# Combine weights of a mixture of experts: spread over the partitions by DMA instead of by a selector matmul

### Which function is being tuned?

```python
logits = xf @ gate_weight.T; scores = sigmoid(logits); sfc = scores + e_score_correction_bias
gmask = top 4 of 8 groups by their largest sfc        # per token
topk_idx = top 6 of where(gmask, sfc, 0)
tw = scores[topk_idx]; tw = 2.5 * tw / (sum(tw) + 1e-20)
combine[token, topk_idx] = tw                          # 1024 tokens x 32 experts
for gu, dn, c in zip(experts_gate_up, experts_down, combine.T):
    routed += c[:, None] * ((silu(xf @ gu[:128].T) * (xf @ gu[128:].T)) @ dn.T)
shared = (silu(xf @ shared_gate_w.T) * (xf @ shared_up_w.T)) @ shared_down_w.T
x = x + routed + shared
```

### Which lines change?

The combine weights stay float32. They are transposed into `combT` (32 experts on 32 partitions). The rows of the first two experts go by DMA from one partition of `combT` to all 128 partitions of `cb`; all rows are written to DRAM (`comb_rows`), and each further expert's row is read from there into all 128 partitions, on the same queue as the expert weights. VectorE reads `cb` from SBUF in place of the PSUM bank. The freed bank gives up two buffers. The shared experts run element by element: (expert 0, element 0), (1, 0), (0, 1), (1, 1). The copies of element 0's output out of PSUM wait for the step before the last only.

```diff
-        sel = sf("sel", [PARTS * NE, NE * P], BF16)
+        cb = sf("cb", [P, 2, B * T], F32)
-        combT = sf("combT", [PARTS * NE, B * T], BF16)
+        combT = sf("combT", [NE, B * T], F32)
+        comb_rows = nc.dram_tensor("comb_rows", (NE, B * T), F32, kind="Internal").ap()
+        SHARED_STEPS = tuple((e, c) for c in range(2) for e in range(SHARED))
@@ SyncE
-            sp.dma_start(sel[:], ins["sel"]).then_inc(gate_in, 16)
+            def load_expert(e, j):
+                sp.wait_ge(wdn_ok, e - 1)
+                sp.dma_start(wf_raw[:, j], ins["wf"][bass.ds(e, 1)].rearrange("o p n -> p (o n)"))\
+                    .then_inc(wf_in[j], 16)
+            def spread_comb(r, j):
+                sp.dma_start(cb[:, j], comb_rows[bass.ds(r, 1)].rearrange("o t -> (o t)").partition_broadcast(P))\
+                    .then_inc(cb_in[j], 16)
             for j in range(2):
                 sp.dma_start(wf_raw[:, j], ins["wf"][j]).then_inc(wf_in[j], 16)
-            with sp.Fori(1, EXPERTS // 2) as i:
+            for j in range(2):
+                load_expert(SHARED + j, j)
+            sp.wait_ge(combT_ok, 1)
+            for j in range(2):
+                sp.dma_start(cb[:, j], combT[j:j + 1].unsqueeze(1).broadcast_to([1, P, B * T])).then_inc(cb_in[j], 16)
+            sp.dma_start(comb_rows, combT[:]).then_inc(comb_out, 16)
+            sp.wait_ge(comb_out, 16)
+            with sp.Fori(2, EXPERTS // 2) as i:
                 for j in range(2):
-                    sp.wait_ge(wdn_ok, i * 2 + j - 1)
-                    sp.dma_start(wf_raw[:, j], ins["wf"][bass.ds(i * 2 + j, 1)].rearrange("o p n -> p (o n)"))\
-                        .then_inc(wf_in[j], 16)
+                    load_expert(i * 2 + j, j)
+                    sp.wait_ge(gc_ok, i * 4 + 2 * j - 6)
+                    spread_comb(i * 2 + j - SHARED, j)
@@ ScalarE, output
-            act.wait_ge(d_ps, 2 * EXPERTS)
-            for r in range(2):
-                act.activation(yT[:, r], banks[:, YF_BANK + r], ACT.Copy).then_inc(yT_a, 1)
+            for c in range(2):
+                act.wait_ge(d_ps, 2 * EXPERTS - 1 + c)
+                act.activation(yT[:, 2 * c], banks[:, YF_BANK + 2 * c], ACT.Copy).then_inc(yT_a, 1)
@@ VectorE
-                dve.tensor_tensor(gc[:, c], banks[:, C_BANK], sg[:, c], ALU.mult).then_inc(gc_ok, 1)
+                dve.tensor_tensor(gc[:, c], cb[:, j, c * 512:(c + 1) * 512], sg[:, c], ALU.mult).then_inc(gc_ok, 1)
@@ TensorE
-                pe.matmul(banks[:, C_BANK], sel[:, bass.ds((e - SHARED) * P, P)], combT[:, c * 512:(c + 1) * 512],
-                          start=True, stop=True).then_inc(c_ps, 1)
-                if not first_step:
-                    pe.wait_ge(hid_ok, n)
-                product(U_BANK, NI).then_inc(u_ps, 1)
+                if not isinstance(n, int) or n >= 2:
+                    pe.wait_ge(hid_ok, n - 1)
+                product(G_BANK + slot, 0).then_inc(g_ps, 1)
+                product(U_BANK + slot, NI).then_inc(u_ps, 1)
+            gate_up_shared(0)
+            gate_up_shared(1)
+            turn3(1)
+            down_shared(0)
+            pe.wait_ge(nTl3_ok, 4)
+            logits(1)
+            pe.wait_ge(lgT_ok, 2)
+            turn_logits()
+            gate_up_shared(2)
+            down_shared(1)
+            gate_up_shared(3)
+            pe.wait_ge(sc_ok, 1)
+            down_shared(2)
+            gate_up(4, 0, 0, SHARED, 0)
             turn_weights()
-            spread_weight(2 * SHARED, 0, SHARED)
+            down_shared(3)
+            pe.wait_ge(combT_ok, 1)
```

More of the change, by code:

```diff
@@ L49 @@
 WEXP = GU + C
-PARTS = 3
 NONE, TAKEN = -1e30, 1e30
@@ L190, in mk_decoder @@
         comb = sf("comb", [P, NT, NE], F32)
-        cres = sf("cres", [P, NT, NE], F32)
-        parts = sf("parts", [P, NT, PARTS, NE], BF16)
-        combT = sf("combT", [PARTS * NE, B * T], BF16)
+        combT = sf("combT", [NE, B * T], F32)
         sg = sf("sg", [P, 2, 512], F32)
@@ L201, in mk_decoder @@
         stage_f.close()
-        YF_BANK, G_BANK, C_BANK, U_BANK = 0, 4, 6, 7
-        L_BANKS = (C_BANK, G_BANK + 1)
+        comb_rows = nc.dram_tensor("comb_rows", (NE, B * T), F32, kind="Internal").ap()
+        YF_BANK, G_BANK, U_BANK = 0, 4, 6
+        L_BANKS = (U_BANK + 1, YF_BANK + 2)
+        N_BANK = YF_BANK + 3
+        CT_BANKS = (G_BANK + 1, U_BANK + 1)
+        SHARED_STEPS = tuple((e, c) for c in range(2) for e in range(SHARED))
         S_BANK, PT_BANK, O_BANK, MISC = 0, 4, 6, 7
@@ L269, in mk_decoder @@
         sc_ok = sem("sc_ok")
-        parts_ok = sem("parts_ok")
+        comb_ok = sem("comb_ok")
         combT_ps = sem("combT_ps")
@@ L277, in mk_decoder @@
         g_ps = sem("g_ps")
-        c_ps = sem("c_ps")
+        comb_out = sem("comb_out")
+        cb_in = [sem("cb_in0"), sem("cb_in1")]
         u_ps = sem("u_ps")
@@ L606, in _, with split_expert @@
             low_part(1, 1, slice(GU, WEXP), 2, wdn_ok)
-            with pool.Fori(1, EXPERTS // 2) as i:
-                for j in range(2):
[L609 to L616, removed]
+            def split_expert(e, j, landed, last_use):
+                pool.wait_ge(wf_in[j], landed)
+                pool.wait_ge(u_ps, last_use)
+                pool.sem_inc(pool_go, 1)
+                split_part(j, e, slice(0, GU), 1, wgu_ok)
+                pool.wait_ge(d_ps, last_use)
+                pool.sem_inc(pool_go, 1)
+                split_part(j, e, slice(GU, WEXP), 2, wdn_ok)
+            for j in range(2):
+                split_expert(SHARED + j, j, 32, SHARED_STEPS.index((j, 1)) + 1)
+            with pool.Fori(2, EXPERTS // 2) as i:
+                for j in range(2):
+                    split_expert(i * 2 + j, j, i * 16 + 16, i * 4 + 2 * j - 2)
         @block.scalar
@@ L866, in _ @@
                 if v == 1:
-                    act.wait_ge(gate_in, 48)
+                    act.wait_ge(gate_in, 32)
                     act.activation(wg_h[:], wg[:], ACT.Copy).then_inc(wg_hi, 1)
@@ L887, in high_h, with copy_logits @@
                 act.activation(hid_h[:, c], hid[:, c], ACT.Copy).then_inc(hh_ok, 1)
+            def copy_logits(c):
+                act.wait_ge(lg_ps, c + 1)
+                act.activation(lgT[:, c * 512:(c + 1) * 512], banks[0:NE, L_BANKS[c]], ACT.Copy).then_inc(lgT_ok, 1)
             root3(1)
-            act.wait_ge(lg_ps, 1)
-            act.activation(lgT[:, 0:512], banks[0:NE, L_BANKS[0]], ACT.Copy).then_inc(lgT_ok, 1)
+            copy_logits(0)
             silu(0, 0)
+            high_h(0, 0)
+            silu(1, 1)
             for k in range(2):
                 high_n(1, k)
-            high_h(0, 0)
-            act.wait_ge(lg_ps, 2)
-            act.activation(lgT[:, 512:], banks[0:NE, L_BANKS[1]], ACT.Copy).then_inc(lgT_ok, 1)
+            high_h(1, 1)
+            copy_logits(1)
             act.wait_ge(lgN_ps, 1)
-            act.activation(sc[:], banks[:, C_BANK, 0:NT * NE].rearrange("p (t e) -> p t e", e=NE), ACT.Sigmoid)\
+            act.activation(sc[:], banks[:, N_BANK, 0:NT * NE].rearrange("p (t e) -> p t e", e=NE), ACT.Sigmoid)\
                 .then_inc(sc_ok, 1)
[L901 to L910, removed]
+            silu(2, 0)
+            high_h(2, 0)
+            silu(3, 1)
+            silu(4, 0)
+            high_h(3, 1)
+            act.wait_ge(combT_ps, 1)
+            act.activation(combT[:].rearrange("p (a n) -> p a n", a=2), banks[0:NE, CT_BANKS[0]:CT_BANKS[1] + 1:2], ACT.Copy)\
+                .then_inc(combT_ok, 1)
             with act.Fori(1, EXPERTS // 2 - 1) as i:
@@ L1259, in _, with weigh_gate, low_hidden @@
             norm3(1)
-            for k in range(2):
-                low_n(1, k)
             base_f = 0
-            def weigh_gate(n, c):
+            def weigh_gate(n, c, j, landed):
                 dve.wait_ge(sg_ok, n + 1)
-                dve.wait_ge(c_ps, n + 1 - 2 * SHARED)
-                dve.tensor_tensor(gc[:, c], banks[:, C_BANK], sg[:, c], ALU.mult).then_inc(gc_ok, 1)
+                if c == 0:
+                    dve.wait_ge(cb_in[j], landed)
+                dve.tensor_tensor(gc[:, c], cb[:, j, c * 512:(c + 1) * 512], sg[:, c], ALU.mult).then_inc(gc_ok, 1)
             def hidden(n, c):
                 dve.wait_ge(u_ps, n + 1)
-                if isinstance(n, int) and n < 2 * SHARED:
+                if isinstance(n, int):
                     dve.wait_ge(sg_ok, n + 1)
-                    dve.tensor_tensor(hid[:, c], banks[:, U_BANK], sg[:, c], ALU.mult).then_inc(hid_ok, 1)
+                    dve.tensor_tensor(hid[:, c], banks[:, U_BANK + c], sg[:, c], ALU.mult).then_inc(hid_ok, 1)
                 else:
                     dve.wait_ge(gc_ok, n + 1 - 2 * SHARED)
-                    dve.tensor_tensor(hid[:, c], banks[:, U_BANK], gc[:, c], ALU.mult).then_inc(hid_ok, 1)
+                    dve.tensor_tensor(hid[:, c], banks[:, U_BANK + c], gc[:, c], ALU.mult).then_inc(hid_ok, 1)
+            def low_hidden(n, c):
```

(84 more changed lines are left out.)

### What does the profiler show before the change?

How to read it: one execution, slowest core, us unless ns; L and a number is a source line. 1 busy time by engine, 2 the same in 40 slices (tenths; PEclk the granted TensorE clock), 3 DMA queues, 4 the chain that set the end, 5 groups by cost and what they waited for, 6 DMA issues and landing times.

```text
span 996.3 us, 16470 instructions
## 1 busy us (share of the span) xinstructions
PE 923.7 (93%) x4996; PEld 737.0 (74%) x4996; DVE 690.2 (69%) x1023; ACT 616.2 (62%) x1156; POOL 344.7 (35%) x423
## 2 busy tenths in 40 slices
PE   3499895899999999999999999888899999999997
PEld 3378784787878877788787777686677777777775
DVE  6457676788888888888888887457655555555554
ACT  2476673899889899898988998644222222222222
POOL 4244341242424323333333222362334344333340
PEclk9699997999999999999999999899999999999999
DMA  4000000000000000000000000200111111111111
GB/s 149 0 2 1 0 0 0 16 18 0 16 1 0 16 0 16 0 16 0 0 0 0 0 0 1 66 4 29 48 33 46 47 47 47 45 34 47 47 32 43
DMA packets 10778, 21.62 MB, mean 22 GB/s; under 512 B 2465, under 2 KB 5153, under 8 KB 10530
## 3 DMA queue, kind: packets, MB, share of 16 engines
q1 hardware_dynamic: 10754, 21.32, 7.1%
HBM read 20.27 MB, written 1.05 MB: 21 GB/s over the span
## 4 chain that ended last, share of the span: by engine, by line
PE 64%; DVE 15%; issue 11%; ACT 8%; POOL 1%; DVEq 0%; ACTq 0%; POOLq 0%
PE banks L1742 8%; PE banks L1740 8%; PE banks L1741 8%; PE banks L1504 6%; DVE nmax L1144 4%; PE banks L1515 3%; DVE pT_l L1150 3%; PE banks L1700 3%; PE banks L1516 3%; PE banks L1701 3%; PE banks L1702 3%; PE banks L1397 3%; PE banks L1494 3%; PE banks L1495 3%; DVE k_st L1139 2%
## 5 line engine op out<-in xcount | busy, mean ns | idle before, releaser
L1150 DVE TENSOR_TENSOR pT_l<-banks,pT_h 128x512 fp32r<-128x512 f32 x256 | 168.1, 686 | 60.1 <-ACT pT_h L764 55.8
L1144 DVE TENSOR_REDUCE nmax<-banks 128x1 f32<-128x1024 f32 x128 | 156.7, 1224 | 9.4 <-PE banks L1495 3.4
L1504 PEld LDWEIGHTS banks<-ident,probs 128*128 128x128 f32 x1024 | 121.3, 140 | 46.4 <-DVE pT_l L1150 22.1
L1504 PE MATMUL banks<-ident,probs 128*128 128x128 f32 x1024 | 149.9, 274 | 5.1 <-DVE pT_l L1150 2.6
L764 ACT ACTIVATE pT_h<-banks 128x512 fp32r<-128x512 f32 x256 | 144.6, 596 | 9.3 <-PE banks L1504 4.9
L758 ACT ACTIVATE probs<-banks,nmax 128x1024 f32<-128x1024 f32 x128 | 142.7, 1114 | 6.3 <-DVE nmax L1144 5.2
L1515 PE MATMUL banks<-pT_h,v_hl 128*128 128x512 f32 x256 | 120.5, 471 | 3.5 <-DVE pT_l L1150 3.3
L1740 PE MATMUL banks<-nT_h,wf_h 128*128 128x512 f32 x272 | 118.8, 437 | 1.6 <-DVE hid L1272 1.6
L887 ACT ACTIVATE hid_h<-hid 128x512 fp32r<-128x512 f32 x68 | 43.0, 632 | 123.6 <-DVE hid L1275 111.9
L534 POOL TENSOR_TENSOR o_all<-o_all,o_low 64x512 f32 (+1 forms) x32 | 41.2, 1288 | 205.8 <-ACT o_low L771 205.8
L1742 PE MATMUL banks<-nT_h,wf_l 128*128 128x512 f32 x272 | 107.5, 395 | 0.0
(11 more groups left out here) (238 smaller groups left out, 1972.5 us busy)
## 6 DMA issues: line engine op xcount, KB each, us to landing
wf_raw<-wf_dram SPq DMA_DIRECT2D x34, 384.0 KB, 3.0
wraw<-wx_dram SPq DMA_DIRECT2D x8, 384.0 KB, 3.1
x_sb<-x_dram SPq DMA_DIRECT2D x2, 512.0 KB, 4.1
ctxT<-ctxT_dram SPq DMA_DIRECT2D x1, 1024.0 KB, 6.9
out_dram<-y_out SPq DMA_DIRECT2D x4, 256.0 KB, 2.5
sel<-sel_dram SPq DMA_DIRECT2D x1, 768.0 KB, 6.2
wqkv<-wqkv_dram SPq DMA_DIRECT2D x1, 384.0 KB, 5.7
wp<-wp_dram SPq DMA_DIRECT2D x1, 256.0 KB, 6.0
```

What stands on the lines that cost most here:

```text
L1144: dve.tensor_reduce(nmax[:, h * QB + q:h * QB + q + 1], banks[:, S_BANK + 2 * (q % 2):S_BANK + 2 * (q % 2) + 2] .rearrange("p a n -> p (a ...
L1150: dve.tensor_tensor(pT_l[:, kb % 4], banks[:, PT_BANK + kb % 2], pT_h[:, kb % 4].bitcast(F32), ALU.subtract).then_inc(pTl_ok, 1)
L1504: mm = pe.transpose(banks[:, PT_BANK + kb % 2, q * P:(q + 1) * P], probs[:, h, q, kb * P:(kb + 1) * P], ident[:])
```

### How long did it take before?

| | |
|---|---|
| median of 3 runs | 996.62 us (994.47 to 997.95) |
| the profiled execution: its time, its span | 998.14 us, 996.3 us |
| busy: TensorE, VectorE, ScalarE, GpSimd | 923.7, 690.2, 616.2, 344.7 us |
| routed stage, 723 to 988 us: TensorE busy | 264.23 of 265.00 us |
| first stage with shared experts, 670 to 706 us: TensorE busy | 31.23 of 36.00 us |
| selector matmuls, 750 to 930 us | 41, mean 392 ns |

### What was expected?

TensorE was taken to bound the kernel where the change acts. Gains of 15 us in routed steps, 1 us from order and 1 us from earlier output copies gave about 979 us; plus 32 us startup delay, 1011 us, range 977 to 1017.

### What happened to the run time?

The kernel now needs 1.5% more time.

The changed kernel takes 1010.66 us (1008.92 to 1012.9, 4 runs) against 996.27 us (994.47 to 997.95, 4 runs) in the same comparison: a ratio of 1.0146, 95% interval 1.0118 to 1.0174. It is slower by 14.4 us. The profiled execution took 1010.11 us and spans 1008.1 us.

A forecast was written before the change was run, and what follows sets the result against it.

The forecast's parts named there:

- TensorE saves 0.24 us in each routed step: Routed steps: dropping the selector's matmul issues frees 0.24 us on the path in each of 64 steps, 15 us.
- A transfer out of one partition takes about 20 us: Start of routed steps: each 512 KB transfer reading one partition 128 times takes 20 us, between bounds of 4 and 45.
- The queue passes the delay on: Behind the two rows: row write and expert 4's weights finish at 48 us, wanted after about 16; costs 32 us.
- The sum of 979 + 32 us: Whole kernel: about 979 us from the gains alone, plus 32 us lost at the routed steps' start, gives 1011 us.
- The new order of the shared steps and the shorter chain of the weights, 1 us: Before the first routed `down`: step 1 fills the second element's wait, but the weights' chain limits the gain to 1 us.
- A slow repeated read of one row in DRAM: Routed steps: row reads from DRAM, needed every 8.3 us, if slow would be worse than the range; no separate chance given.

### Why was the prediction right?

It forecast 1011 us, and 1010.66 us was measured. The mechanism was right: the first rows come late out of one SBUF partition, the queue passes the delay on, and this outweighs what the routed steps gain. That the number came within 0.4 us is luck, since two errors of about 3 us cancelled.

The main cause of the slowdown is the pair of transfers that spread the first two rows out of one SBUF partition each: 18.9 us for 512 KB, on the queue that carries nearly all of the kernel's data (37.45 of 37.73 MB), where TensorE had nothing else to do. The rest of the change gains: with the two rows taken from DRAM like the other thirty and all else as changed, the kernel took 985.83 us, 24.8 us less than the changed one and 1.4% less than before.

- **TensorE saves 0.24 us in each routed step.** Right. The traces show 58 steps in 255.58 us before and in 241.67 us after, 4.407 and 4.167 us a step. VectorE's new multiplication reads both inputs from SBUF, and its mean is 701 ns against 692 before; TensorE does not wait for it, being busy in 249.00 of 249.00 us from 750 to 999 us.
- **A transfer out of one partition takes about 20 us.** The loads over all partitions gave only bounds, 4 and 45 us; 20 was a choice between them that no row supported, and it came close to the measured 18.9 us. VectorE could start on the two rows 21.6 and 40.4 us after the first was issued. With the same transfer reading 128 source partitions it landed in 3.4 us and the kernel took 982.05 us; with half of the bytes in the same 128 reads the distance was 9.2 us. Both give about 28 KB per us out of one partition (524,288 bytes in 18.9 us, 262,144 in 9.2). By the Trainium skill, SBUF — State Buffer, "Door 1: The DMA port swizzle", a partition lies behind one of 16 ports and a port moves about 27 GB/s; the measured rate agrees. Whether the limit is the port, the partition or the repeated reading of the same bytes no run here tells: no source of several partitions behind one port was tried, and none of different rows in one partition.
- **The queue passes the delay on.** Right. Expert 4 is the first whose weights stand behind the slow rows in the queue, and step 8 is its first step. I counted 48 us until its weights were split for gate and up; they were ready 748.56 - 702.19 = 46.4 us after the copy into `combT`, and `gate_up` of step 8 began 0.05 us later. The write of 128 KB ahead of them took 39.5 us behind the two rows and 1.9 us without them.
- **The sum of 979 + 32 us.** Its two terms were each a little off, in opposite ways. With a fast source the kernel took 982.05 us, not 979, and the slow source cost 1010.66 - 982.05 = 28.6 us, not 32. I had counted 16 us until TensorE wants expert 4's weights, as if the steps before them ran without any delay; but even a fast transfer stops TensorE: with the rows out of DRAM it was ready for them 724.8 - 703.9 = 20.9 us after the copy, and 17.2 us after it with the source over 128 partitions. The differences to the measured 46.4 us, 25.5 and 29.2 us, are nearly all of what the slow source costs against these two kernels in the traces, 26.1 and 29.8 us. So the way of the weights through DMA instead of through TensorE costs time at the start even when it is fast.
- **The new order of the shared steps and the shorter chain of the weights, 1 us.** Undersized in its first part: from the first `gate_up` to the copy into `combT` the trace shows 4.2 us less, and three variants of the changed kernel, which share this part, show the same within 0.1 us. But this is more than given back: from that copy to `down` of step 8 the kernel before took 22.2 us, and the one with rows out of DRAM 28.9 us. With the rows out of DRAM the gain as a whole is then what the routed steps (13.9 us in 58 of them) and the end (1.2 us) give, less 2.5 us. The parts of these 4.2 us were not run alone.
- **A slow repeated read of one row in DRAM.** It did not happen: 512 KB out of one 4 KB row landed in 4.0 us, no slower than 512 KB of x.

A cost that the sum lacked is the clock. While it waited, TensorE lost its granted clock, as the windows of the changed kernel show (after the window: length, then busy us and instructions of PE, PEld, DVE, ACT and POOL, PEclk, DMA share, GB/s):

```profile
701.00:726.70 25.70, 4.52 (x20) 3.30 (x18) 2.53 (x5) 2.13 (x3) 1.13 (x2) 0.65 0.88 26
726.70:750.00 23.30, 15.62 (x46) 11.67 (x47) 6.80 (x9) 2.97 (x5) 3.15 (x4) 0.73 0.83 97
750.00:999.00 249.00, 249.00 (x1078) 201.92 (x1076) 141.62 (x179) 73.47 (x120) 102.92 (x117) 1.00 0.31 104
```

The mean falls to 0.65 and 0.73 of full speed. In the timeline it is a distance of 0.43 us between matmuls at half of the clock, 1.2 GHz, instead of 0.23 us at 2.4 GHz:

```profile
729.43 0.63 PE L1771 MATMUL banks<-nT_h,wf_h 128*128 128x512 f32 x1
729.86 0.63 PE L1772 MATMUL banks<-nT_l,wf_h 128*128 128x512 f32 x1
...
733.00 0.40 PE L1771 MATMUL banks<-nT_h,wf_h 128*128 128x512 f32 x1
733.23 0.39 PE L1772 MATMUL banks<-nT_l,wf_h 128*128 128x512 f32 x1
```

From 726.71 to 732.42 us 13 matmuls went at the slow distance, 13 x 0.2 = 2.6 us lost. This lay within the wait for the second row and so cost nothing of its own there; after the second wait the clock was low until about 749.6 us, and of that only the part behind 748.61 us, some 0.6 us, is not hidden behind expert 4's weights. In the kernels with a fast source no later wait hides it: with the rows out of DRAM nine matmuls went at the slow distance behind the first wait, 1.9 us lost, and with the source over 128 partitions 1.6 us. So the clock is part of why the fast source gave 982 us and not 979, and it moves the total of the changed kernel by only 0.6 us.

### What carries over to other kernels?

Before a value is spread over partitions by DMA, look at how many partitions are on the source side: bytes out of a single partition cost here 19 us for 512 KB, while the same spread out of one DRAM row took 4 us, so writing to DRAM first (1.9 us) and reading back was the shorter way. A slow transfer on a queue delays all that stands behind it; find what the next consumer needs from the same queue and price that too. And a matmul that a DMA replaces saves its issue time in every step but puts the DMA's latency once into the first one: here, with the rows out of DRAM, a wait of 5.6 us and 1.9 us at half of the clock behind it.

### What did the runs show of the hardware that was not expected?

Reading one 4 KB row of DRAM 128 times is as fast as reading 512 KB of distinct data: 4.0 us at the median, with 384 KB of weights on the same queue every 8.3 us, at 104 GB/s over the routed stage. And TensorE's granted clock came back only some 5.7 us after it had resumed work behind the wait of 20.9 us (at half speed from 726.71 to 732.42 us), although it issued matmuls without a break in that time. After the waits of 5.6 us (rows out of DRAM) and 2.4 us (source over 128 partitions) it came back 4.0 and 3.2 us after work resumed.

The clock can also fall after the work has resumed. In the kernel that transfers half rows TensorE waited 1.95 us, started again at the fast distance, and went over to the slow one some 0.9 us later, without another wait:

```profile
734.42 0.50 PE L1775 MATMUL banks<-nT_h,wf_h 128*128 128x512 f32 x1 [1.95 <-POOL wf_l L615]
734.75 0.40 PE L1776 MATMUL banks<-nT_l,wf_h 128*128 128x512 f32 x1
...
735.75 0.63 PE L1776 MATMUL banks<-nT_l,wf_h 128*128 128x512 f32 x1
736.18 0.63 PE L1777 MATMUL banks<-nT_h,wf_l 128*128 128x512 f32 x1
```
